# Row scores in two column tiles of 64 queries in an attention and feed-forward kernel

### Which function is being tuned?

```python
x = L0_attn_x                        # (2, 512, 512) fp32
xn = _layernorm(x, axis=-1)
# attention: 32 heads of 16, one shared key and value head, causal
scores = jnp.einsum('bqhd,bkd->bhqk', q, k1) / jnp.sqrt(jnp.float32(HD))
scores = jnp.where(causal, scores, -jnp.inf)
weights = jax.nn.softmax(scores, axis=-1)
attn = jnp.einsum('bhqk,bkd->bqhd', weights, v1)
attn = attn.reshape(b, t, H * HD) @ wo_w.T + wo_b
# feed-forward: silu(gate) * up, then down, octonion products with ternary weights
x = x + attn + ffn(xn)
```

### What was edited?

The unit of row scores becomes a block of 64 queries. Two heads of four stand on the two halves of PSUM's partitions: for each pair of heads, the matmul of one head writes partitions 0 to 63 and that of the other writes 64 to 127. Each block's keys go to its own last query, 64 to 512 in steps of 64, where before they went to the end of a block of 128. The mask is 64 by 64 and is written to all 128 partitions at once by a matmul with a 64 x 128 operand that holds the 64 x 64 identity twice (`pick`). There are eight blocks in six units; the first unit holds three. Each block has one reduction over all four heads. The maxima are stored to HBM and loaded back in the order of the blocks.

```diff
@@ -42,7 +42,11 @@
 PW = GH * sum(WIDTH)
 DIAG = [s for s, (kc, t) in enumerate(BLOCKS) if kc == t]
 
-UNITS = [(1, (0, 1, 2, 3), 2), (0, (0, 1, 2, 3), 4), (2, (0, 1), 1), (2, (2, 3), 1), (3, (0, 1), 1), (3, (2, 3), 1)]
+QB = 64
+NQ = T // QB
+HP = GH // 2
+UNITS = [((0, 0, 0), (1, 0, 2 * QB), (2, 1, 0)), ((3, 0, 0),), ((4, 0, 0),), ((5, 0, 0),), ((6, 0, 0),), ((7, 0, 0),)]
+ONE_BANK = 4
 NU = len(UNITS)
 UNIT_AT = {0: 0, 2: 1, 3: 2, 5: 3, 7: 4, 9: 5}
 
...
@@ -156,15 +160,16 @@
-        maskq = sb("maskq", [P, P], BF16)
-        negm = sb("negm", [P, 2, GH, TT])
-        mparts = sb("mparts", [P, 2, 2, GH * TT], BF16)
-        mrows = sb("mrows", [2 * GH * TT, 2, P], BF16)
+        pick = sb("pick", [QB, 2, QB], BF16)
+        maskq = sb("maskq", [QB, QB], BF16)
+        negm = sb("negm", [P, 2, HP, NQ])
+        mparts = sb("mparts", [P, 2, 2, HP * NQ], BF16)
+        mrows = sb("mrows", [2 * HP * NQ, 2, P], BF16)
-        m_dram = nc.dram_tensor("minus_maxima", [NG, 2 * GH * TT, P], BF16, kind="Internal").ap()
+        m_dram = nc.dram_tensor("minus_maxima", [NG, 2, 2, HP * T], BF16, kind="Internal").ap()

...
@@ -247,10 +252,11 @@
 
             def load_maxima(g):
                 sp.wait_ge(mt_read, g + 1)
-                sp.dma_start(m_dram[g], mrows[:, g % 2, :]).then_inc(mrow_st[g % 2], 16)
+                sp.dma_start(m_dram[g].rearrange("h r (s q) -> (r s) h q", q=QB),
+                             mrows[:, g % 2, :].rearrange("s (h q) -> s h q", h=2)).then_inc(mrow_st[g % 2], 16)
                 sp.wait_ge(mrow_st[g % 2], 16 * (g // 2 + 1))
-                sp.dma_start(qstack[BANDS:ROWS, (g % SLOTS) * GW:(g % SLOTS + 1) * GW],
-                             m_dram[g].rearrange("(r s) q -> r (s q)", r=2)).then_inc(mrow_ld[g % 2], 16)
+                sp.dma_start(qstack[BANDS:ROWS, (g % SLOTS) * GW:(g % SLOTS + 1) * GW].rearrange("r (h x) -> r h x", h=2),
+                             m_dram[g].rearrange("h r x -> r h x")).then_inc(mrow_ld[g % 2], 16)
 
             out_t = out.rearrange("(n p) d -> p n d", p=P)
 
...
@@ -289,19 +295,22 @@
-            for m in (identf, ident16, identb, maskq):
+            for m in (identf, ident16, identb, pick, maskq):
-            pool.wait_ge(filled, 7)
+            pool.wait_ge(filled, 8)
-            pool.wait_ge(filled, 8)
+            pool.wait_ge(filled, 9)
+            nc.gpsimd.affine_select(out=pick[:], in_=pick[:], compare_op=ALU.not_equal, fill=1.0, base=0,
+                                    pattern=[[0, 2], [-1, QB]], channel_multiplier=1).then_inc(consts, 1)
-                                    pattern=[[-1, P]], channel_multiplier=1).then_inc(consts, 1)
+                                    pattern=[[-1, QB]], channel_multiplier=1).then_inc(consts, 1)

...
@@ -673,23 +682,21 @@
-                bank = 4 * (g < EARLY) + 2 * (n % 2)
-                banks = slice(bank, bank + len(heads) // per)
                 dve.wait_ge(rows_ready, NU * g + n + 1)
-                if t < 2:
-                    src = ps[:, banks, 0:per * keys].rearrange("p b (h k) -> p (b h) k", h=per)
-                else:
-                    src = ps[:, banks, 0:keys]
-                nc.vector.tensor_reduce(negm[:, g % 2, heads[0]:heads[-1] + 1, t], src, axis=AX.X, op=ALU.max,
-                                        negate=True).then_inc(rows_used, 1)
+                for a, at, col in UNITS[n]:
+                    bank, keys = 4 * (g < EARLY) + 2 * (n % 2) + at, QB * (a + 1)
+                    if a < ONE_BANK:
+                        src = ps[:, bank, col:col + HP * keys].rearrange("p (h k) -> p h k", h=HP)
+                    else:
+                        src = ps[:, bank:bank + HP, 0:keys]
+                    last = nc.vector.tensor_reduce(negm[:, g % 2, :, a], src, axis=AX.X, op=ALU.max, negate=True)
+                last.then_inc(rows_used, 1)
 
...
@@ -897,25 +904,31 @@
-                t, heads, per = UNITS[n]
-                keys = (t + 1) * P
-                for at in range(len(heads) // per):
-                    bank = 4 * (g < EARLY) + 2 * (n % 2) + at
-                    diag = ps[:, bank, 0:per * keys].rearrange("p (h k) -> p h k", h=per)[:, :, keys - P:keys]
-                    nc.tensor.matmul(diag, identb[:], maskq[:].unsqueeze(1).to_broadcast([P, per, P]),
-                                     start=True, stop=False, skip_group_check=True)
-                    for a in range(per):
-                        at_q = (g % SLOTS) * GW + heads[at * per + a] * T + t * P
-                        last = nc.tensor.matmul(ps[:, bank, a * keys:(a + 1) * keys], qstack[0:BANDS, at_q:at_q + P],
-                                                kstack[0:BANDS, (g // GB) * T:(g // GB) * T + keys],
-                                                start=False, stop=a == per - 1, skip_group_check=True)
+                for a, at, col in UNITS[n]:
+                    keys = QB * (a + 1)
+                    banks = [4 * (g < EARLY) + 2 * (n % 2) + (at if a < ONE_BANK else h) for h in range(HP)]
+                    cols = [col + h * keys if a < ONE_BANK else 0 for h in range(HP)]
+                    if a < ONE_BANK:
+                        ends = ps[:, banks[0], col:col + HP * keys].rearrange("p (h k) -> p h k", h=HP)[:, :, keys - QB:keys]
+                        nc.tensor.matmul(ends, pick[:].rearrange("p h q -> p (h q)"), maskq[:].unsqueeze(1).to_broadcast([QB, HP, QB]),
+                                         start=col == 0, stop=False, skip_group_check=True)
+                    else:
+                        for bank in banks:
+                            nc.tensor.matmul(ps[:, bank, keys - QB:keys], pick[:].rearrange("p h q -> p (h q)"), maskq[:],
+                                             start=True, stop=False, skip_group_check=True)
+                    for bank, c0, h in zip(banks, cols, range(HP)):
+                        for half in range(2):
+                            at_q = (g % SLOTS) * GW + (HP * half + h) * T + a * QB
+                            last = nc.tensor.matmul(ps[half * QB:(half + 1) * QB, bank, c0:c0 + keys], qstack[0:BANDS, at_q:at_q + QB],
+                                                    kstack[0:BANDS, (g // GB) * T:(g // GB) * T + keys],
+                                                    start=False, stop=True, skip_group_check=True)
                 last.then_inc(rows_ready, 1)
 
             def turn_maxima(g):
                 pe.wait_ge(mparts_ready, g + 1)
                 if g == NG - 1:
                     pe.wait_ge(rows_used, NU * NG)
-                nc.tensor.transpose(ps[0:2 * GH * TT, 4 * (g + 1 < EARLY) + 3, 0:P // 2].bitcast(BF16),
+                nc.tensor.transpose(ps[0:2 * HP * NQ, 4 * (g + 1 < EARLY) + 3, 0:P // 2].bitcast(BF16),
                                     mparts[:, g % 2].rearrange("p a s -> p (a s)"), identb[:]).then_inc(mt_ready, 1)
 
             def scores_by_column(g, s):
```

More of the change, by code:

```diff
@@ L485, in _ @@
                     if m == MF - 1 and b == B - 1:
-                        act.wait_ge(filled, 8)
+                        act.wait_ge(filled, 9)
                         nc.scalar.activation(spare[:], ones[:, 0:1], ACT.Exp)
@@ L691, in split_maxima @@
                     dve.wait_ge(mt_ready, g - 1)
-                flat = negm[:, g % 2].rearrange("p h t -> p (h t)")
+                flat = negm[:, g % 2].rearrange("p h a -> p (h a)")
                 nc.vector.tensor_copy(mparts[:, g % 2, 0, :], flat).then_inc(m1_ready, 1)
@@ L701, in copy_maxima @@
                     dve.wait_ge(mrow_st[g % 2], 16 * (g // 2))
-                nc.vector.tensor_copy(mrows[:, g % 2, :], ps[0:2 * GH * TT, 4 * (g + 1 < EARLY) + 3, 0:P // 2].bitcast(BF16)).then_inc(mt_read, 1)
+                nc.vector.tensor_copy(mrows[:, g % 2, :], ps[0:2 * HP * NQ, 4 * (g + 1 < EARLY) + 3, 0:P // 2].bitcast(BF16)).then_inc(mt_read, 1)
             def turn_sums(g):
@@ L768, in _ @@
                 nc.tensor.matmul(ps[:, 7, :], zeros[:, 0:P], zeros, start=True, stop=True)
-            pe.wait_ge(consts, 4)
+            pe.wait_ge(consts, 5)
             def transposes(n):
```

### What did one profiled run look like?

The page is one execution under the profiler, slowest core; times in us unless marked ns, Lnnn a source line. Parts: engine busy times, 40 slices in busy tenths (PEclk is TensorE's granted clock), DMA queues, the critical chain, the costliest instruction groups (busy, mean ns, idle before and its releaser), DMA issues.

```text
span 332.7 us, 5087 instructions
## 1 busy us (share of the span) xinstructions
PE 322.1 (97%) x1909; PEld 154.2 (46%) x1909; DVE 223.9 (67%) x376; ACT 162.9 (49%) x284; POOL 102.0 (31%) x137
## 2 busy tenths in 40 slices
PE   7999999998999999899999999999999999999995
PEld 2545444444554455454445445544554454434441
DVE  4679974996455765886787677767876875752114
ACT  1536278767533333664456445544655464453420
POOL 4110003848444444332223222311332232222220
PEclk9999999999999999999999999999999999999999
DMA  7951000263100000010111011101101110000003
GB/s 252 385 213 34 32 32 33 84 186 110 34 0 3 0 0 4 0 48 6 49 50 40 13 49 51 32 20 49 49 21 33 49 44 8 34 4 32 34 33 126
DMA packets 16825, 18.94 MB, mean 57 GB/s; under 512 B 3969, under 2 KB 13185, under 8 KB 16801
## 3 DMA queue, kind: packets, MB, share of 16 engines
q1 hardware_dynamic: 15984, 18.06, 16.7%
q10 hardware_dynamic: 816, 0.56, 0.5%
HBM read 13.23 MB, written 5.37 MB: 56 GB/s over the span
## 4 chain that ended last, share of the span: by engine, by line
PE 79%; DVE 10%; issue 3%; ACT 2%; DMA 2%; SPq 2%; POOL 0%; POOLq 0%; DVEq 0%; ACTq 0%
PE ps L851 16%; PE ps L882 10%; PE ps L942 10%; PE ps L909 9%; PE ps L931 9%; PE ps L785 8%; PE ps L959 6%; DVE negm L685 5%; PE ps L905 4%; PE ps L791 2%; SPq L243 2%; DMA x_sb<-x 1%; DVE xnT L715 1%; PE ps L776 1%; PE ps L868 1%
## 5 line engine op out<-in xcount | busy, mean ns | idle before, releaser
L685 DVE TENSOR_REDUCE negm<-ps 128x4 f32<-128x1024 f32 (+2 forms) x96 | 98.9, 1041 | 23.8 <-PE ps L909 23.8
L851 PE MATMUL ps<-xhl,mgu 128*128 128x512 f16 (+1 forms) x352 | 78.9, 379 | 0.0
L503 ACT ACTIVATE mgu<-ps 128x512 f32<-128x512 f32 x80 | 47.3, 597 | 43.5 <-PE ps L931 42.1
L503 ACT ACTIVATE early<-ps 128x512 f32<-128x512 f32 x80 | 47.3, 597 | 42.6 <-PE ps L931 41.2
L931 PE MATMUL ps<-raw,kstack 98*128 98x512 bf16 x160 | 59.9, 381 | 0.1
L909 PE MATMUL ps<-kstack,raw 96*128 96x256 bf16 (+3 forms) x256 | 56.2, 299 | 0.0
L882 PE MATMUL ps<-mdT,hbuf 128*128 128x512 f16 (+1 forms) x176 | 52.5, 379 | 0.0
L851 PEld LDWEIGHTS ps<-xhl,mgu 128*128 128x128 f16 (+1 forms) x352 | 34.5, 99 | 38.5 <-issue 0.6
L905 PE MATMUL ps<-maskq,identb 128*128 128x128 bf16 (+2 forms) x176 | 42.9, 244 | 1.6 <-DVE negm L685 1.3
L344 POOL TENSOR_SCALAR_AFFINE_SELECT mgu<-mgu 128x512 f32<-128x512 f32 x32 | 20.3, 635 | 65.8 <-ACT mgu L503 65.6
L344 POOL TENSOR_SCALAR_AFFINE_SELECT early<-early 128x512 f32<-128x512 f32 x32 | 20.3, 634 | 64.9 <-ACT early L503 64.7
(11 more groups left out here) (92 smaller groups left out, 305.7 us busy)
## 6 DMA issues: line engine op xcount, KB each, us to landing
raw<-q_parts SPq DMA_DIRECT2D x96, 64.0 KB, 2.3
q_parts<-hbuf SPq DMA_DIRECT2D x8, 256.0 KB, 2.3
out<-x_sb SPq DMA_DIRECT2D x8, 256.0 KB, 2.0
early<-wqT SPq DMA_DIRECT2D x1, 1024.0 KB, 7.7
x_sb<-x SPq DMA_DIRECT2D x2, 512.0 KB, 12.2
wo_sb<-woT SPq DMA_DIRECT2D x1, 1024.0 KB, 16.0
q_parts<-hbuf SPq DMA_DIRECT2D x8, 128.0 KB, 1.7
raw<-wg SPq DMA_DIRECT2D x1, 680.0 KB, 9.3
```

Source lines behind the costliest of these rows:

```text
L503: nc.scalar.activation(dst, ps[:, 4 + s % 2, :].rearrange("p (h q) -> p h q", h=GH), ACT.Exp, scale=float(HD) ** -0.5).then_inc(exp_ready, 1)
L685: nc.vector.tensor_reduce(negm[:, g % 2, heads[0]:heads[-1] + 1, t], src, axis=AX.X, op=ALU.max, negate=True).then_inc(rows_used, 1)
L851: last = nc.tensor.matmul(ps[0:rows, bank, :], w[:, c, m * P:m * P + rows], xh[:, c, t], start=c == 0 and h == 0, stop=c == DC - 1 and h == 1)
```

### How long did it take before?

| | |
|---|---|
| median of 3 runs | 334.38 us (334.33 to 334.42) |
| the profiled execution's own time | 334.44 us |
| its span in the profile | 332.7 us |
| TensorE (PE) busy | 322.1 us, 97% |
| VectorE (DVE) busy | 223.9 us, 67% |
| ScalarE (ACT) busy | 162.9 us, 49% |
| GpSimd (POOL) busy | 102.0 us, 31% |
| chain that ended last, PE's share | 79% |
| granted TensorE clock | 1.0 throughout |

### Faster or slower?

Change in run time: +6.5%.

The changed kernel takes 355.67 us (median of 4 runs, 355.49 to 357.16); the kernel before took 334.4 us beside it. The ratio is 1.0646, with a 95% interval of 1.0617 to 1.0675: 21.3 us slower. The span of the profiled execution went from 332.7 to 353.8 us.

The account below looks back on a forecast made before the run. TensorE was taken to bound the kernel: 0.5 us a group saved by columns against 1.5 and 0.2 us for switches, net 1.2 us, 19 us over 16 groups, plus a quarter to third of 10 us for the mask: 356 us, 345 to 367.

Parts of the forecast that it names:

- The bound: Attention steps: TensorE, busy 29.73 of 30 us, sets the time; VectorE has some 7 us spare, so smaller reductions bring nothing.
- The columns: Masks and row scores: fewer streamed columns, two tiles at once, take a group from 3.0 to 2.5 us, saving 0.5 us.
- The allowance: Masks and row scores: small matmuls held to about 0.05 us by weight loads make a group 2.5 us, not 2.35 us.
- The changes between wide and narrow: Eight blocks a group, wide mask to narrow scores and back: about 1.5 us, plus 0.2 us for the second tile's start.
- The 64-row mask: Mask operand: if a mode of its own, six more switches a group add up to 10 us; a quarter to third counted.
- The way to the other side: Rival: switches between 128 and 64 columns cost nothing, 0.5 us a group saved gives 326.5 us; chance of faster 0.08.

### Why was the prediction right?

**The main cause.** The prediction was 356 us, 345 to 367; 355.67 us was measured. The kernel became 21.3 us slower because each group of four heads now makes TensorE change its tile shape 20 times more, at about 0.1 us each: 16 x 20 x 0.1 = 32 us, against 10 us saved by shorter keys. Leaving the blocks as they are and only writing the masks in the scores' own column tiles, which takes 10 of the changes out of each group, brought the time from 355.67 to 342.1 us though it added 192 matmuls. Splitting each score matmul of the kernel before into two column tiles, with masks, keys and reductions as they were, cost 33.0 us; splitting the masks too, which adds matmuls but takes away 10 changes a group, brought that down to 15.8 us.

**The bound.** The prediction said that TensorE sets the time and that VectorE's smaller reductions bring nothing. Both held: the reductions lost 5.4 us of busy time, and VectorE waited 19.8 us longer for the row scores.

**The columns.** It said that two tiles of 64 stream side by side and save 0.5 us a group, 0.64 us by columns less an allowance for small matmuls held to 0.05 us by their weight loads. Side by side is right. The allowance, for which no row stood, was not needed: four score matmuls of 64 columns with four weight loads pass in 0.06 us inside one tile shape, and blocks of 64 against blocks of 128, with the same changes of shape, differ by 10.0 us, the full 0.64 us a group.

**The changes between wide and narrow.** The prediction read 0.10 us in and 0.11 us out from a transpose with a 32-column operand, charged each of eight blocks with both, and added 0.2 us a group for the later start of the second tile: 27 us in all. This carried the forecast, and it holds for 64 columns: 0.10 us into the scores and 0.13 us out, the later start included. Over the trace of the changed kernel these steps exceed their columns by 29.7 us, of which the kernel before already paid 2.8 us at its transposes and sums: 27 us. The Trainium skill's page "TensorEngine Tiling (Array Packing)", section Key Properties, says that changing the tiling mode drains TensorE while going from tile to tile does not. The traces agree that each change costs time, about 0.1 us here, and that going between the two tiles of one shape does not; that it is a drain they do not show.

**The 64-row mask.** It left open whether the mask's 64-row operand is a shape of its own, and counted a quarter to a third of 10 us for it. It is one: with that operand on 128 partitions, the lower half zero, the kernel took 348.63 us, 7.0 us less (9.0 us less at the full clock). Here the prediction was 4 to 6 us too low. The Trainium skill's page "TensorEngine Tiling (Array Packing)", section Available Configurations, lists 64 x 128 as a configuration of its own beside 128 x 128. By that the full 10 us was to be charged, and the run agrees within about 1 us at the full clock, within 3 us by the medians.

**What made up for it.** The forecast of 356 us is nearer to 355.67 us than its terms were, and that is in part luck. The mask's rows were 4 to 6 us too few, by the two ways of measuring them. Against that stood 2 us too many for weight loads, and something that the forecast left out: a change of shape takes the place of waits and small gaps that the kernel before had anyway. Six of its masks came late, by 2.7 us in all, and one of the changed kernel's by 0.5 us; the idle time that the profile puts down to the reductions fell from 1.3 to 0.5 us, and VectorE's share of the chain from 10% to 4%. Another 3 us or so are the few nanoseconds (6 in the median) by which an ordinary step between column scores, masks and row scores exceeds its columns; they are part of the changes' time now. Both are read from the traces; no run measures them by themselves.

**The way to the other side**, free changes of shape and 326.5 us, is excluded by the same runs. The other account that would have given the same time, two tiles that stream one after the other and 20.5 us more, fits the total but not the trace, where four matmuls of 512 columns take 0.55 us and not 0.85 us, nor the run with the masks in the scores' column tiles, where it expected 362 us and 342.1 us were measured. A third account, 78 ns for each of the 272 matmuls that the change adds, expected 371 us there.

### What carries over to other kernels?

Count the changes of tile shape before splitting matmuls into tiles: each costs about 0.1 us here, the streaming of some 240 columns, so a short stay in narrow tiles has to save more than twice that. Put everything that belongs to a stay, masks and initial values too, into the same rows-by-columns shape, and run all narrow work of a stage together; the same arithmetic took 355.67 us with wide masks and 342.1 us with narrow ones. When two accounts give the same total, look for an edit on which they differ in sign.

### What did the runs show of the hardware?

- A 64-row operand costs a change of shape even with all 128 columns in use (0.31 us for 0.22 us from a 512-column matmul to the mask), while 80, 96, 98 and 128 rows follow one another without a gap.
- Going straight from 64-column to 32-column tiles costs 0.13 us, no less than going back to the whole array.
- At a change of shape the next weights are loaded only when their matmul starts: at all 390 changes of the changed kernel the load came at most 5 ns ahead of it. Inside one shape they are loaded ahead (0.21 us in the median), and a 64-column matmul with its own weights took about 15 ns (four in 0.06 us).
